# A decoder layer on one core: attention scores on 32 rows per head, plain transposed keys, biases outside the projections, cross value projection in three pieces

### Which function is being tuned?

```python
def attention(x):                       # x is layer-normed
    q = rope(x @ Wq.T + bq); k = rope(x @ Wk.T + bk); v = x @ Wv.T + bv
    att = softmax(causal(q @ k.T / sqrt(32)))
    return (att @ v) @ Wo.T + bo
def cross(x, cond):                     # qdq: round to 255 steps per row
    q = qdq(x) @ qdq(wq).T + bq
    k, v = split(cond @ wkv.T + bkv)
    o = softmax(q @ k.T / sqrt(32)) @ v
    return qdq(o) @ qdq(wp).T + bp
x = x + attention(layernorm(x))
x = x + cross(layernorm(x), ctx)
x = x + experts(layernorm(x))           # top 8 of 64, capacity 128
```

### Which lines change?

Scores of one head are a product of their own on that head's 32 rows (partitions), four heads at four row offsets one after the other, each into its own bank, against keys that are merely transposed (`kT`, `xkT`); a bank then holds heads 0, 4, 8, 12 plus its number, and the rows of Wo are reordered to suit. The bias products go: q and k biases are added, rotated and transposed, where VectorE evacuates the transposed q and k; the cross key bias where it evacuates the transposed keys; the cross value bias by GpSimd; those of v and o together with the residual input by GpSimd. The cross value projection is issued as 6 + 3 + 3 products into bank 7 during the cross softmax, where ScalarE now copies each group's turned probabilities right after the next group's exponentials.

```diff
             def project(b, hi, lo, name, first=0, end=3 * KT):
                 w_hi, w_lo = W[name]
-                steps = [(bias_of[:, BIASES.index(name), :], bias_rows[:, :])]
+                steps = []
...
-            def scores(b, g, q, kb, causal_mask, done):
-                last = pe.matmul(bank[:, b, :], q[:, g, :], kb[:, g, :, :].rearrange("p j t -> p (j t)"),
-                                 start=True, stop=not causal_mask)
+            def scores(banks, rows_of, q, keys, causal_mask, done):
                 if causal_mask:
-                    last = pe.matmul(bank[:, b, :], idb[:, :], mask_add[:, :].unsqueeze(1).to_broadcast([P, GH, P]),
-                                     start=False, stop=True)
-                last.then_inc(done, 1)
+                    for b in banks:
+                        pe.matmul(bank[:, b, :], idb[:, :], mask_add[:, :].unsqueeze(1).to_broadcast([P, GH, P]),
+                                  start=True, stop=False)
+                for i in range(NG):
+                    for b, j in zip(banks, rows_of):
+                        own = slice(j * DH, (j + 1) * DH)
+                        last = pe.matmul(bank[:, b, i * P:(i + 1) * P], q[own, i, :], keys[own, i, :],
+                                         start=not causal_mask, stop=not causal_mask or i == NG - 1)
+                        if i == NG - 1:
+                            last.then_inc(done, 1)
...
                 if with_cross:
...
-                    for g in range(NG):
-                        scores(CROSS_BANK[g], g, cqT, xkbd, False, p_xs)
+                    scores(CROSS_BANK, range(GH), cqT, xkT, False, p_xs)
+                if with_self:
+                    project(7, cT_hi, cT_lo, "xv", end=XV_FIRST)
+                    until(pe, d_qT, cur)
+                    until(pe, d_kT, cur)
+                    scores(SELF_BANK[0:2], (0, 1), qT, kT, True, p_s)
+                    until(pe, a_xk, cur)
+                if with_cross:
+                    until(pe, g_xvb, prev)
                 for g in range(NG):
+                    if with_self and 0 < g < 3:
+                        at = XV_FIRST + (g - 1) * XV_NEXT
+                        last = project(7, cT_hi, cT_lo, "xv", first=at, end=at + XV_NEXT)
...
                     if with_cross:
                         until(pe, a_xexp, nth(prev, 4, g + 1))
                         turn_probs(CROSS_BANK[g], g, p_xpT)
-                    if with_self and g < 2:
...
-                        scores(SELF_BANK[g], g, qT, kbd, True, p_s)
...
+                        if g > 0:
+                            until(pe, a_xpT, nth(prev, 4, g))
+                            weigh(5 if g < 3 else 3, g - 1, xv1, p_xpv)
+                    if g == 2 and with_self:
+                        scores(SELF_BANK[2:4], (2, 3), qT, kT, True, p_s)
+                if with_cross:
+                    until(pe, a_xpT, nth(prev, 4, NG))
+                    weigh(3, NG - 1, xv1, p_xpv)
                 if with_self:
                     turn(1, xk_sb, p_xkT)
-                    scores(4, 3, qT, kbd, True, p_s)
-                    project(3, cT_hi, cT_lo, "xv").then_inc(p_xv, 1)
...
# ScalarE
-                if with_self:
...
-                    spread_keys(6, kbd, (0, 1)).then_inc(a_kbd, 1)
                 if with_cross:
-                    for g in range(NG):
+                    cross_exp(0, prev)
+                    for g in range(1, NG):
                         cross_exp(g, prev)
-                    for g in range(NG):
-                        copy_cross_probs(g, prev)
+                        copy_cross_probs(g - 1, prev)
+                    copy_cross_probs(NG - 1, prev)
...
-                            spread_keys(1, xkbd, range(GH)).then_inc(a_xkbd, 1)
...
# VectorE
-                    dve.tensor_scalar(qT[:, :, :].rearrange("p g t -> p (g t)"), bank[:, 2, :], SCALE, None,
-                                      ALU.mult).then_inc(d_qT, 1)
+                    dve.scalar_tensor_tensor(out=qT[:, :, :].rearrange("p g t -> p (g t)"), in0=bank[:, 2, :],
+                                             scalar=SCALE, in1=q_biasT[:, :], op0=ALU.mult,
+                                             op1=ALU.add).then_inc(d_qT, 1)
+                    until(dve, p_qkT, nth(cur, 2, 2))
+                    dve.tensor_tensor(wide_a[:, 0:D], bank[:, 6, :], k_biasT[:, :], ALU.add).then_inc(d_kT, 1)
                 if with_cross:
                     until(dve, a_exp, nth(prev, 4, 4))
-                    for g in (0, 1):
-                        group_max(CROSS_BANK[g], g, p_xs, nth(prev, 4, g + 1), d_xmax)
-                if with_self:
-                    until(dve, p_qkT, nth(cur, 2, 2))
-                    for j in (2, 3):
-                        last = dve.tensor_copy(kbd[j * DH:(j + 1) * DH, :, j, :],
...
-                    for g in (2, 3):
+                    for g in range(NG):
                         group_max(CROSS_BANK[g], g, p_xs, nth(prev, 4, g + 1), d_xmax)
...
+                if with_self:
+                    until(dve, p_xkT, cur)
+                    dve.tensor_tensor(xkT, bank[:, 1, :].rearrange("p (g t) -> p g t", g=NG),
+                                      xk_bias[:, :].unsqueeze(2).to_broadcast([P, NG, P]), ALU.add).then_inc(d_xkT, 1)
# GpSimd
+                    until(pool, s_x_res, cur * 16)
+                    pool.tensor_tensor(x_res[:, :], x_res[:, :], att_bias[:, :], ALU.add).then_inc(g_res, 1)
                 if with_before:
                     scatter(prev - 1)
+                if with_self:
+                    until(pool, a_xv, cur)
+                    pool.tensor_tensor(xv1[:, :, 0:DH], xv1[:, :, 0:DH],
+                                       xv_bias[:, :].rearrange("p (h d) -> p h d", h=H), ALU.add).then_inc(g_xvb, 1)
```

More of the change, by code:

```diff
@@ L62 @@
 NB = len(BIASES)
-N_INIT = 9
-BEGUN = 5
-WITH_HI = 1 + 2 * KT
+N_INIT = 8
+BEGUN = KT
+WITH_HI = 2 * KT
+XV_FIRST = 6
+XV_NEXT = 3
 RING = 8
@@ L118, in layer @@
         slot_base = sb("slot_base", [P, E])
-        bias_rows = sb("bias_rows", [2 * NB, D], F32R)
-        bias_of = sb("bias_of", [2 * NB, NB, P], F32R)
-        pick = sb("pick", [2 * NB, 2])
+        q_biasT = sb("q_biasT", [P, D])
+        k_biasT = sb("k_biasT", [P, D])
+        xv_bias = sb("xv_bias", [P, D])
+        att_bias = sb("att_bias", [P, D])
+        v_bias = sb("v_bias", [P, KT])
+        xk_bias = sb("xk_bias", [P, NG])
         xq_wT = sb("xq_wT", [P, KT, D], BF16)
@@ L141, in layer @@
         qT = sb("qT", [P, NG, P])
-        kbd = sb("kbd", [P, NG, GH, P])
+        wide_a = sb("wide_a", [P, 4 * D])
+        kT = wide_a[:, 0:D].rearrange("p (g t) -> p g t", g=NG)
         v_sb = sb("v_sb", [P, D])
@@ L153, in layer @@
         xk_sb = sb("xk_sb", [P, D])
-        xkbd = sb("xkbd", [P, NG, GH, P])
+        wide_b = sb("wide_b", [P, 4 * D])
+        xkT = wide_b[:, 0:D].rearrange("p (g t) -> p g t", g=NG)
         xv1 = sb("xv1", [P, H, VW])
@@ L198, in layer @@
         s_hi, s_lo_dve, s_lo_pool = sem("weights_hi"), sem("weights_lo_dve"), sem("weights_lo_pool")
-        s_zeroed, s_wprep = sem("key_blocks_zero"), sem("weight_steps")
+        s_wprep = sem("weight_steps")
+        s_biasT = sem("bias_transposed")
         s_wT, s_wTr = sem("weight_transposed"), sem("weight_transposes_read")
@@ L221, in layer @@
         d_xT, d_rope, d_qT = sem("dve_xT"), sem("dve_rope"), sem("dve_qT")
-        d_kbd = sem("dve_kbd")
+        d_kT, d_xkT = sem("dve_kT"), sem("dve_xkT")
         d_max, d_norm = sem("dve_max"), sem("dve_normed_probs")
@@ L232, in layer @@
         g_x1b, g_tok = sem("pool_x1_bias"), sem("pool_token_number")
+        g_res, g_xvb = sem("pool_residual_bias"), sem("pool_xv_bias")
         weights_in = (("q", qT_w), ("k", kT_w), ("v", vT_w), ("xk", xkT_w), ("xv", xvT_w), ("o", oT_w))
         BY_DVE = 4
-        STAGE = [probs, probsT] + [t[:, :, :, :].rearrange("p g j t -> p g (j t)") for t in (kbd, xkbd)]
-        N_CONST = 12
+        STAGE = [probs, probsT] + [t[:, :].rearrange("p (g n) -> p g n", g=KT) for t in (wide_a, wide_b)]
+        N_CONST = 15
         W = {}
@@ L249, in layer @@
             w_dn.append(sb(f"w_down{k}", [FP, 2, D]))
-        tiles = [t[:, :, :, :].rearrange("p g j t -> p (g j t)") for t in (kbd, xkbd)] + \
+        tiles = [t[:, :] for t in (wide_a, wide_b)] + \
                 [t[:, :, :].rearrange("p g n -> p (g n)") for t in (probs, probsT)]
@@ L300, in _ @@
                 if n == len(STAGE):
-                    for dst, src_c in ((idf, ident_f), (cos_sb, cos_t), (sin_sb, sin_t), (slot_base, slot0),
-                                       (pick, pick_t)):
+                    for dst, src_c in ((idf, ident_f), (cos_sb, cos_t), (sin_sb, sin_t), (slot_base, slot0)):
                         sp.dma_start(dst[:, :], src_c).then_inc(s_const, 16)
@@ L305, in _ @@
                         sp.dma_start(x3T[:, k * P:(k + 1) * P], src_c).then_inc(s_const, 16)
```

(117 more changed lines are left out.)

39 lines of the change are left out of this document (8 added, 31 removed).

### Where does the old version spend its time?

One profiled execution on the slowest core, in us unless ns is written; L12 is line 12 of the kernel. 1 busy time (PEld: TensorE's weight loads), 2 busy tenths in 40 slices (PEclk: granted clock), 3 DMA queues, 4 the chain that ended last, 5 costly groups with the idle time before them and its releaser, 6 DMA issues.

```text
span 1930.9 us, 31892 instructions
## 1 busy us (share of the span) xinstructions
PE 1714.5 (89%) x9064; PEld 1203.0 (62%) x9128; DVE 1252.4 (65%) x3136; ACT 927.0 (48%) x2737; POOL 555.1 (29%) x564
## 2 busy tenths in 40 slices
PE   3999999999999999999999999999838777777773
PEld 2677777767777776777777667777526454454452
DVE  7677777777777777777778777777623333333332
ACT  3465554556655455665455556555514333333231
POOL 4013333223333322333332233333231212222122
PEclk9999999999999999999999999999968889998997
DMA  9712222211111000000100000010257899998883
GB/s 366 302 41 105 93 83 79 75 66 67 39 31 33 28 22 22 22 22 22 38 27 22 22 22 22 22 38 22 66 142 197 232 239 227 237 231 233 216 211 43
DMA packets 119233, 194.42 MB, mean 101 GB/s; under 512 B 34374, under 2 KB 51142, under 8 KB 119209
## 3 DMA queue, kind: packets, MB, share of 16 engines
q1 hardware_dynamic: 89512, 156.27, 25.1%
q0 software_dynamic: 29696, 37.87, 9.9%
HBM read 126.61 MB, written 130.29 MB: 133 GB/s over the span
## 4 chain that ended last, share of the span: by engine, by line
PE 66%; DMA 22%; DVE 5%; issue 4%; ACT 1%; POOL 1%; POOLq 0%; SPq 0%; DVEq 0%
PE bank L403 33%; DMA out<-x,slots 21%; PE bank L414 9%; PE bank L431 5%; PE bank L423 5%; PE bank L386 4%; PE bank L409 3%; DVE kbd L1001 2%; PE bank L439 2%; PE bank L566 1%; PE bank L417 1%; PE bank L391 1%; PE bank L493 1%; POOL routed L1225 1%; DVE x L1179 0%
## 5 line engine op out<-in xcount | busy, mean ns | idle before, releaser
L1225 POOL DMA_INDIRECT routed<-row,slots x256 | 271.1, 1059 | 284.1 <-DVE chosen_before L930 210.6
L679 ACT ACTIVATE probs<-bank,small 128x128 f32<-128x128 f32 x1024 | 321.6, 422 | 45.5 <-DVE small L895 44.7
L1217 POOL TENSOR_TENSOR small<-small,half 128x1 f32<-128x1 f32 x96 | 53.8, 561 | 578.0 <-DVE small L850 578.0
L1305 POOL DMA_INDIRECT out<-x,slots x64 | 99.3, 1552 | 377.7 <-DVE slots L1177 260.6
L895 DVE TENSOR_REDUCE small<-bank 128x4 f32<-128x512 f32 x256 | 171.2, 688 | 54.4 <-PE bank L417 47.2
L679 ACT ACTIVATION_READ_ACCUMULATOR probs<-bank,small 128x1 f32 x512 | 152.7, 302 | 0.0
L423 PEld LDWEIGHTS bank<-idf,probs 128*128 128x128 f32 x1024 | 119.1, 141 | 51.2 <-issue 27.9
L414 PE MATMUL bank<-kbd,qT 128*128 128x512 f32 x256 | 135.9, 612 | 6.7 <-DVE kbd L1001 6.7
L423 PE MATMUL bank<-idf,probs 128*128 128x128 f32 x1024 | 138.3, 273 | 2.2 <-DVE probs L1061 1.4
L666 ACT ACTIVATE probsT<-bank 128x512 f32<-128x512 f32 x256 | 137.2, 635 | 3.5
L431 PEld LDWEIGHTS bank<-xv,probsT 128*128 128x128 f32 x1024 | 121.7, 192 | 11.1 <-issue 10.3
(11 more groups left out here) (249 smaller groups left out, 4030.2 us busy)
## 6 DMA issues: line engine op xcount, KB each, us to landing
w_gate_up<-in_w_gate SPq DMA_DIRECT2D x64, 384.0 KB, 5.2
w_gate_up<-in_w_up SPq DMA_DIRECT2D x64, 384.0 KB, 6.2
w_down<-in_w_down SPq DMA_DIRECT2D x64, 384.0 KB, 6.9
routed<-empty_row SPq DMA_DIRECT2D x4, 5120.0 KB, 21.7
x_in<-in_x SPq DMA_DIRECT2D x32, 256.0 KB, 2.8
ctx_sb<-in_ctxT_in SPq DMA_DIRECT2D x32, 256.0 KB, 2.8
x_res<-in_x SPq DMA_DIRECT2D x32, 256.0 KB, 2.7
out<-x SPq DMA_DIRECT2D x32, 256.0 KB, 2.0
```

The source lines that it names most:

```text
L679: last = act.activation(probs[:, g, j * P:(j + 1) * P], bank[:, b, j * P:(j + 1) * P], ACT.Exp, bias=negmax[:, h:h + 1], **({"accum_out": ...
L1225: pool.indirect_dma_start(routed, bass.IndirectOffsetOnAxis(ap=slots[:, k:k + 1], axis=0), row[:, :], None, bounds_check=SLOTS - 1, oob_is ...
L1305: pool.indirect_dma_start(out.rearrange("b p d -> (b p) d"), bass.IndirectOffsetOnAxis(ap=token_of[k % 2], axis=0), scaled_y[k % 2][:, :], ...
```

### How fast was the old version?

| | |
|---|---|
| median time | 1933.59 us |
| profiled execution | 1932.8 us, span 1930.9 us |
| TensorE busy (PE) | 1714.5 us, 89% of the span |
| VectorE busy (DVE) | 1252.4 us, 65% |
| ScalarE busy (ACT) | 927.0 us, 48% |
| GpSimd busy (POOL) | 555.1 us, 29% |
| 500 to 800 us, inside the loop | PE 298.06, DVE 232.54, ACT 166.22, POOL 97.88 of 300 us; granted TensorE clock 1.00 |

### What was expected?

TensorE was taken to bound the loop's 42.36 us pass; 2.8 + 1.5 + 2.0 = 6.3 us saved, less 1.8, left 4.5, times 32 is 144 us, setup costing a few more: 1792 us, range 1740 to 1850.

### What happened to the run time?

The edit cost 3.4% of the run time.

The changed kernel takes 1999.04 us (median of 8 runs, 1993.97 to 2001.68) against 1933.35 us for the kernel before: a ratio of 1.0335, 95% interval 1.0322 to 1.0349. It is slower. The profiled execution took 1992.14 us, its span 1990.3 us.

What follows compares the result with a forecast made beforehand.

Steps and rivals of the forecast that it cites:

- The step that failed: Whole pass: 1.8 of 6.3 us taken back, as ScalarE's exponentials and copies and VectorE's quantisation chain end some waits; 4.5 left.
- The sum: TensorE savings a pass: 2.8 us for bias products, 1.5 for the hole, 2.0 for scores, together 6.3 us.
- closing a hole at the key blocks: Key blocks, where VectorE's two copies end TensorE's wait: some 1.5 us closes, because plain keys need one copy.
- Bias products: TensorE: six bias products a pass removed, 0.45 to 0.5 us each with some drain, about 2.8 us a pass.
- Scores on 32 rows: Cross and self scores on TensorE: small products on separate row groups overlap, 2 us saved of 6.9, bounds 0 and 4.
- The forecast's way to a slower kernel: Each of the 64 small score instructions pays a drain, 12.2 us a pass against 4.3 saved: about 2185 us; slower 0.05.
- GpSimd's two new additions: GpSimd gains two wide additions in the loop, which may disturb VectorE; no size or chance of its own given.

### Why was the prediction wrong?

The kernel was forecast at 1792 us and took 1999.04. The main cause is the move of the cross value projection. Before, its 3.4 us stood in front of the transposes of the quantised cross output, and covered the time in which ScalarE and VectorE work through the self softmax and the quantisation. Cut in three and moved ahead, among the cross softmax, it leaves TensorE nothing to do there: a hole of 5.8 to 6.0 us in every pass. With the projection put back in one piece and all the rest of the change kept, the kernel took 1919.1 us, 0.9913 (0.9886 to 0.994) of the kernel before. A hole of 3.0 us was left even so, where there had been none: about as much as the work that TensorE was spared in that stretch (13.74 us busy in place of 17.04), which came back as waiting.

The loss of 66 us has three parts, each with its run:

- The half clock. In the hole the granted clock falls from 1.00 to 0.50, and the transposes and int8 products behind it take 5.74 us in place of 3.39. With 24 products a pass, whose results change nothing, put into the hole the clock stayed at 1.00, that stretch took 4.19 us, the rest of the pass was the same to 0.02 us, and the kernel went from 1999.0 to 1947.9 us. More work made it 51 us faster.
- The delay. The pieces hold up the transposes of the cross probabilities, and the late self scores stand in front of the last of them, so that ScalarE waits 2.33 us for its last copy ahead of the self exponentials. With the hole filled in both, at the full clock, the stretch from the cross scores to the quantised output takes 19.03 us in most passes with the pieces early and 17.68 with the projection late, and the kernel 1947.9 against 1913.1 us, 35 us. In the changed kernel, moving only those self scores behind the last cross transposes gave 1976.8 us.
- The gain of the rest. 1913.1 us with the projection late and the hole filled, against 1934.6 for the kernel before measured beside it: 21.5 us gained.

51 + 35 - 21.5 = 64.5 us. The three are steps from one kernel to the next, so they add up to the loss by construction; what the runs show is the size of each.

Point by point:

- The step that failed: of 6.3 us saved in a pass, the forecast took back 1.8 for waits on ScalarE and VectorE. A pass became 2.0 us longer, so 8.3 came back. The step treated TensorE as the bound of the whole pass because the chain of waits lay on it. The stretch from the cross scores to the quantised output is bound nearly as tightly by exponentials, copies, maxima and quantisation: TensorE was busy 17.04 of 17.20 us there before, and with the projection late only 13.74 of 17.70, and the stretch still took 0.45 us longer. Of the work saved there nothing came back as time.
- The sum put the move of the projection at nothing, without a reason, and had no term for the clock, although it counted on an idle TensorE. With the clock kept up by filler, the early pieces cost 35 us; the clock costs 51.
- The forecast counted 1.5 us for closing a hole at the key blocks, where the chain of waits leaves TensorE for VectorE's two copies. That hole was not there: from 727.60 to 729.90 us TensorE was busy 2.14 of 2.30 us, in part with cross scores whose saving was counted apart. In the changed kernel six products of the projection stand at this place; without them TensorE idled 0.55 us there.
- Bias products, 2.8 us a pass forecast: right, or nearly. The stretch from the self value product to the cross scores, which held five of six, fell from 21.72 to 19.54 us, 0.44 each, so 2.6 for six.
- Scores on 32 rows, 2 us of 6.9 saved: too little. The cross scores take 1.10 us in the chain of waits, the two self halves 1.09 each, 3.3 in all, so 3.6 are saved. Four row groups overlap (32 instructions in 1.10 us, 34 ns each), two half as well (16 in 1.09 us). The Trainium skill, "TensorE: Matmul & The Clock Gate", Part 3, says that products sliced to distinct row groups run at the same time; the traces agree with the 34 ns.
- The forecast's way to a slower kernel, a drain at each small product, did not occur: 0.19 us for each of 32 would be 6.1 us, and they took 1.10.
- The strongest rival to the cause above, GpSimd's two new additions, which slow a VectorE product, was cut to one column each: the kernel took 2005.0 us, so they are not the cause of the loss. They may hold back part of the gain at the full clock: with the projection late and the hole filled, TensorE waited 0.33 us for that product in the pass shown. That was not tested.

The gain of 21.5 us with the projection late and the hole filled is less than its loop gives. From the first self value product to the last the profiled execution takes 1277.9 us in place of 1311.4, 33.5 us less, close to what the stretches give (2.2 us gained in one, 0.4 and 0.6 lost in the others, 31 times). But setup takes 10.1 us more: the first self value product starts at 80.06 us where it was at 69.92 (76.47 in the changed kernel).

What remains open: which of the new loads and steps lengthens setup, why the stretch behind the filled hole takes 4.02 us and not 3.39, and why two of the four runs of that kernel took 1918 us and two 1908.

### What carries over to other kernels?

When work is moved on an engine that looks saturated, ask what its old place was covering: a filler is only as good as the wait behind it, and taking work out of a bound engine shows as time only in stretches that no other chain bounds nearly as tightly, so cut a pass into stretches and write down each engine's busy time in each. A piece of another engine in the chain of waits is no proof of a hole: look up the busy time there before counting it as saved. If the engine is TensorE, a new hole can cost twice, once as the wait and once at half clock behind it; putting idle products into the hole is a cheap run that separates the two.

### What did the runs show of the hardware?

- A hole of 5.8 us sent TensorE's clock to 0.50, still there over 4 us after work came back. Holes near 3 us did so in some passes and not in others: behind one of 3.19 us the next stretch had 0.68, behind one of 3.02 us it had 1.00, and behind another of 3.02 us (ending at 321.64 us) 0.67.
- One VectorE product of two tiles in SBUF took 1.64 us in place of 0.69 while GpSimd added two wide tiles, and 0.69 again when that addition was cut to one column. The addition had begun 0.09 us earlier and took 1.18 us. The Trainium skill, "SBUF — State Buffer", section "Who interferes with whom", says that a VectorE instruction with two SBUF inputs contends with a GpSimd instruction that reads SBUF, and that the later one is blocked; the two runs agree with that.
